# A decoder layer on one core: first x tiles turned in setup, stores that outlive the self block, a three-term first expert layer

## What was changed

In setup every load has its own semaphore, the identity is made first, and the first x tiles are turned and split there (class `Turned`) between the turning of the weights and their combination; the PSUM banks of the self block are opened ahead of setup. The waits for landed stores move from the end of the self block into SyncE's second turn of the cross block. The experts' first layer, one fp32 product before, is three fp32r products of high and low parts; VectorE makes these parts of the weights and the rows, and waits for the weights of the next expert first. The second layer is as it was.

```diff
+        mx, sc = C["mx"], C["sc"]
+        pq = [sc[0][:, k, :].rearrange("p (h d) -> p h d", d=P) for k in range(2)]
+        pu = sc[1][:, 0, 0:2 * DL].rearrange("p (a l) -> p a l", a=2)
+        pv = sc[1][:, 1, 0:KVS * D].rearrange("p (g d) -> p g d", d=D)
...
 
         @block.sync
         def _(sp):
-            sp.dma_start(wq[:], I["wq"]).then_inc(loaded_self, 16)
-            sp.dma_start(wku[:], I["wk_up"]).then_inc(loaded_self, 16)
-            sp.dma_start(wvu[:], I["wv_up"]).then_inc(loaded_self, 16)
-            sp.dma_start(wo[:], I["wo"].rearrange("(h p) n -> p h n", p=P)).then_inc(loaded_self, 16)
-            sp.dma_start(wkd[:], I["wk_down"]).then_inc(loaded_self, 16)
-            sp.dma_start(C["wvd"][:], I["wv_down"]).then_inc(loaded_self, 16)
+            sp.dma_start(wq[:], I["wq"]).then_inc(wq_in, 16)
+            sp.dma_start(wku[:], I["wk_up"]).then_inc(up_in, 16)
+            sp.dma_start(wvu[:], I["wv_up"]).then_inc(up_in, 16)
+            sp.dma_start(wkd[:], I["wk_down"]).then_inc(down_in, 16)
+            sp.dma_start(C["wvd"][:], I["wv_down"]).then_inc(down_in, 16)
+            sp.dma_start(wo[:], I["wo"].rearrange("(h p) n -> p h n", p=P)).then_inc(wo_in, 16)
             sp.dma_start(cq[:], I["Wq"]).then_inc(loaded, 16)
...
             pool.dma_start(C["xs"][:], I["x"][0].rearrange("(n p) d -> p n d", p=P)).then_inc(C["x_in"], 16)
+            pool.memset(C["ident"][:], 0.0).then_inc(consts, 1)
+            pool.wait_ge(consts, 1)
+
+            pool.affine_select(out=C["ident"][:], in_=C["ident"][:], compare_op=ALU.not_equal, fill=1.0, base=0,
+                               pattern=[[-1, P]], channel_multiplier=1).then_inc(consts, 1)
             pool.memset(zero[:], 0.0).then_inc(consts, 1)
             pool.memset(empty[:, :, 0:D + 1], 0.0).then_inc(consts, 1)
             pool.memset(empty[:, :, D + 1:ROW], 1.0).then_inc(consts, 1)
-            pool.memset(C["ident"][:], 0.0).then_inc(consts, 1)
             pool.memset(C["mask"][:], 0.0).then_inc(consts, 1)
             pool.memset(C["ones"][:], 1.0).then_inc(consts, 1)
             pool.memset(C["upper"][:], 0.0).then_inc(consts, 1)
             pool.iota(C["expert_u"][:], pattern=[[1, E]], base=0, channel_multiplier=0).then_inc(consts, 1)
-            pool.wait_ge(consts, 8)
-
-            pool.affine_select(out=C["ident"][:], in_=C["ident"][:], compare_op=ALU.not_equal, fill=1.0, base=0,
-                               pattern=[[-1, P]], channel_multiplier=1).then_inc(consts, 1)
+            pool.wait_ge(consts, 9)
 
             pool.affine_select(out=C["mask"][:], in_=C["mask"][:], compare_op=ALU.is_ge, fill=MASKED, base=0,
...
         @block.tensor
         def _(pe):
-            pe.wait_ge(consts, 11)
-            pe.wait_ge(loaded_self, 16 * 6)
+            pe.wait_ge(consts, 2)
+            pe.wait_ge(wq_in, 16)
             for h in range(HS):
                 t = pe.transpose(pq[h // 4][:, h % 4, :], wq[:, h * D:(h + 1) * D], C["ident"][:])
                 if h % 4 == 3:
                     t.then_inc(turned, 1)
+            pe.wait_ge(up_in, 32)
             pe.transpose(pu[:, 0, :], wku[:], C["ident"][0:DL, 0:DL])
             pe.transpose(pu[:, 1, :], wvu[:], C["ident"][0:DL, 0:DL]).then_inc(turned, 1)
+            first.turn(pe, C["xs"], C["ident"])
             pe.wait_ge(copied, 3)
             for h in range(HS):
                 t = pe.matmul(pa[:, h, :], wqT[:, h, :], upT[:, 0, :], start=True, stop=True)
             t.then_inc(combined, 1)
+            pe.wait_ge(wo_in, 16)
             for h in range(HS):
                 t = pe.matmul(pv[DL * (h % REP):DL * (h % REP) + DL, h // REP, :], upT[:, 1, :], wo[:, h, :],
...
             dve.tensor_copy(upT[:], pu[:]).then_inc(copied, 1)
+            first.low(dve)
+            dve.wait_ge(down_in, 32)
+            for c in range(4):
+                dve.wait_ge(down_high, 1 + c)
+                dve.tensor_tensor(C["wk_lo"][:, :, c * DL:(c + 1) * DL], wkd[:].rearrange("p (g l) -> p g l", l=DL),
+                                  f(C["wk_hi"][:, :, c * DL:(c + 1) * DL]), ALU.subtract).then_inc(low, 1)
             dve.wait_ge(combined, 1)
-            dve.wait_ge(loaded_self, 16 * 6)
             for c in range(2):
                 dve.wait_ge(high, 2)
                 dve.tensor_tensor(twice(C["aq_lo"], c), pa[:], f(twice(C["aq_hi"], c)), ALU.subtract).then_inc(low, 1)
-            for c in range(4):
-                dve.wait_ge(high, 3 + c)
-                dve.tensor_tensor(C["wk_lo"][:, :, c * DL:(c + 1) * DL], wkd[:].rearrange("p (g l) -> p g l", l=DL),
-                                  f(C["wk_hi"][:, :, c * DL:(c + 1) * DL]), ALU.subtract).then_inc(low, 1)
             dve.wait_ge(combined, 2)
             dve.tensor_copy(C["bo"][:], pv[:]).then_inc(low, 1)
...
             for k, name in enumerate(("ln_l_g", "ln_l_b", "ln_m_g", "ln_m_b")):
                 act.dma_start(C["gb"][:, k:k + 1], I[name].rearrange("(p a) -> p a", a=1)).then_inc(loaded, 16)
+            act.wait_ge(down_in, 32)
+            for c in range(4):
+                act.activation(C["wk_hi"][:, :, c * DL:(c + 1) * DL],
+                               wkd[:].rearrange("p (g l) -> p g l", l=DL), ACT.Copy).then_inc(down_high, 1)
+            first.high(act)
             act.wait_ge(combined, 1)
             for c in range(2):
                 act.activation(twice(C["aq_hi"], c), pa[:], ACT.Copy).then_inc(high, 1)
-            act.wait_ge(loaded_self, 16 * 6)
-            for c in range(4):
-                act.activation(C["wk_hi"][:, :, c * DL:(c + 1) * DL],
-                               wkd[:].rearrange("p (g l) -> p g l", l=DL), ACT.Copy).then_inc(high, 1)
 
 
...
             n, r = t.shape[0], k + self.n * again
             done.done(dve.tensor_scalar(o, t, self.mv[0:n, k, 0:1], self.root[0:n, r:r + 1], ALU.subtract, ALU.mult))
+
+
+class Turned:
+
+
+    def __init__(self, m, x_in):
+        self.x_in = x_in
+        self.xT = m.sb("xT", [P, T])
+        self.hi, self.lo = m.split("xTs", [P, T])
+        self.turned = Count(m.sem("x_turned"), 1, 0)
+        self.high_done = Count(m.sem("x_high"), 1, 0)
+        self.low_done = Count(m.sem("x_low"), 1, 0)
+        self.kept = Count(m.sem("x_kept"), 1, 0)
+
+    def turn(self, pe, xs, ident, b=0):
+        pe.wait_ge(self.x_in, 16 * b + 16)
+        for t in range(NT):
+            last = pe.transpose(self.ps[:, t * P:(t + 1) * P], xs[:, t, :], ident[:])
+        self.turned.done(last)
+
+    def high(self, act, b=0):
+        self.turned.now(act, b, 1)
+        self.high_done.done(act.activation(self.hi[:], self.ps, ACT.Copy))
+
+    def low(self, dve, b=0):
+        self.high_done.now(dve, b, 1)
+        self.low_done.done(dve.tensor_tensor(self.lo[:], self.ps, f(self.hi[:]), ALU.subtract))
+        self.kept.done(dve.tensor_copy(self.xT[:], self.ps))
 
 
...
@@ -581,14 +613,9 @@
                     sp.dma_start(C["vals"][b].rearrange("(s x) p k c -> x s p k c", x=2)[x, :, x * DH:x * DH + TAIL, FULL, :]
                                  .rearrange("s p c -> p s c"),
                                  vout[TAIL * b:TAIL * (b + 1), n % VOUTS, :].rearrange("p (s x c) -> p x s c", x=2, c=P)[:, x, :, :]
-                                 ).then_inc(v_kept[n % VOUTS], 16)
+                                 ).then_inc(tail_kept[min(b, 1)], 16)
             x1_done.now(sp, B - 1, NT)
             sp.dma_start(C["x1all"][:, B - 1, :, :], x1[:]).then_inc(x1_kept.sem, 16)
-
-            sp.wait_ge(stored, 16 * SETUP_STORES)
-            x1_kept.now(sp, B - 1, 16)
-            for k in range(VOUTS):
-                sp.wait_ge(v_kept[k], 16 * (len(range(k, B * FULL, VOUTS)) + (2 * B if k == n % VOUTS else 0)))
 
         @block.tensor
...
                     o_done.before(sp, j, 1, 2)
+                    if first:
+                        for k in range(VOUTS):
+                            sp.wait_ge(C["v_kept"][k], 16 * len(range(k, B * FULL, VOUTS)))
+                        sp.wait_ge(C["tail_kept"][0], 32)
                     for x in range(2):
                         sp.dma_start(v[x][:].rearrange("p k c -> p (k c)"),
                                      C["vals"].rearrange("b s p k c -> (b s) p (k c)")[bass.ds(j - 1 + x, 1)]
                                      .rearrange("s p c -> p (s c)")).then_inc(v_in[x], 16)
+                    if first:
+                        sp.wait_ge(C["tail_kept"][1], 32 * (B - 1))
+                        sp.wait_ge(C["x1_kept"], 16 * B)
 
             sp.dma_start(C["wout"][:], I["Wout"].rearrange("(s p) n -> p s n", p=P)).then_inc(C["wout_in"], 16)
-            turns(sp, load)
+            turns(sp, load, lambda j, s, u: load(j, s, u, first=True))
...
-        xeT = [m.sb(f"xeT{s}", [P, CAP]) for s in range(2)]
+        xeT_hi, xeT_lo = zip(*(m.split(f"xeT{s}", [P, CAP]) for s in range(2)))
+        wf_hi, wf_lo = zip(*(m.split(f"wf{s}", [P, FF]) for s in range(2)))
```

(108 more changed lines are left out.)

## What the kernel has to compute

```python
x = _layernorm(x + self_attn(x, wq, wk_down, wv_down, wk_up, wv_up, wo))       # 8 heads, 2 kv heads, 32 latent dims
x = _layernorm(x + cross_attn(ctx, x, ...))                                    # 16 heads of 64, keys: ctx and x
# experts: two of eight per token, at most 640 rows each
h = gelu(einsum('ecd,edf->ecf', exp_batches, c_fc))                            # 128 -> 512
exp_out = einsum('ecf,efd->ecd', h, c_proj)                                    # 512 -> 128
x = _layernorm(x + combine(exp_out, weights))
```

## The kernel as it stood

| what | value |
|---|---|
| median of 3 runs | 960.45 us (960.02 to 961.88) |
| profiled execution: its own time, span | 960.5 us, 958.7 us |
| granted TensorE clock, mean of the span | 0.942 |
| busy: PE, DVE, POOL, ACT | 828.1, 641.0, 521.2, 459.0 us |
| setup: end of its last operation (DVE, bo) | 19.35 us |
| the x1 store in the self block: issue ends; next block's first DMA issue | 254.65 us; 257.28 us |
| landing of a `wp` load in the expert block (median from issue) | 4.0 us |
| first product of expert 0; end of span | 849.87 us; 958.7 us |

### Its profile

How to read it: one execution, slowest core, us unless ns; L and a number is a source line. 1 busy time by engine, 2 the same in 40 slices (tenths; PEclk the granted TensorE clock), 3 DMA queues, 4 the chain that set the end, 5 groups by cost and what they waited for, 6 DMA issues and landing times. The chain is left out here.

```text
span 958.7 us, 16610 instructions
## 1 busy us (share of the span) xinstructions
PE 828.1 (86%) x5488; PEld 505.9 (53%) x5488; DVE 641.0 (67%) x1061; ACT 459.0 (48%) x638; POOL 521.2 (54%) x363
## 2 busy tenths in 40 slices
PE   3777898986699999999999999999999988159980
PEld 3545565654456555655565555555555435147860
DVE  1656878676468788878887888788878547412325
ACT  1453656563456555555555565556565513113321
POOL 4121222120087868686868787778777814725452
PEclk9978999998899999999999999999999999569995
DMA  6990122222701110111011001101110010114324
GB/s 207 250 207 17 44 87 75 57 71 77 210 7 56 55 37 18 55 55 32 23 55 55 21 33 55 55 20 35 55 55 9 25 44 26 53 45 131 99 68 131
DMA packets 78394, 64.89 MB, mean 68 GB/s; under 512 B 5138, under 2 KB 66506, under 8 KB 78232
## 3 DMA queue, kind: packets, MB, share of 16 engines
q1 hardware_dynamic: 72632, 57.28, 21.4%
q0 software_dynamic: 3040, 6.11, 2.0%
q10 hardware_dynamic: 2688, 1.05, 0.4%
HBM read 35.59 MB, written 28.33 MB: 67 GB/s over the span
## 5 line engine op out<-in xcount | busy, mean ns | idle before, releaser
L1224 POOL TENSOR_TENSOR psum<-psum,probsx 128x1024 f32<-128x1024 f32 (+1 forms) x128 | 313.5, 2449 | 11.1
L402 DVE TENSOR_REDUCE halves<-mx 128x2 f32<-128x668 f32 x256 | 212.5, 851 | 72.3 <-PE mx L368 69.0
L1354 ACT ACTIVATE probsx<-sc 128x1024 f32<-128x1024 f32 x192 | 196.1, 1025 | 64.7 <-PE sc L1279 55.4
L1299 PE MATMUL sc<-probsx,v 128*64 128x512 f32 x640 | 154.8, 605 | 2.1 <-ACT probsx L1354 1.1
L1224 POOL TENSOR_TENSOR psum<-probsx 128x1024 f32<-128x1024 f32 x32 | 76.7, 2397 | 111.0 <-ACT probsx L1354 111.0
L1392 DVE RECIPROCAL rdenx<-denx 128x512 f32<-128x512 f32 x32 | 107.3, 3353 | 28.5 <-ACT denx L1364 28.5
L516 POOL TENSOR_SCALAR_AFFINE_SELECT probs<-probs 128x256 f32<-128x256 f32 x64 | 25.5, 410 | 138.6 <-ACT probs L895 138.6
L368 PE MATMUL mx<-ks,qs 64*128 64x334 f32 x512 | 84.1, 342 | 7.4 <-ACTq L238 7.4
L1299 PEld LDWEIGHTS sc<-probsx,v 128*64 128x64 f32 x640 | 39.3, 136 | 95.0 <-issue 69.6
L1273 PE MATMUL sc<-qs,ks 64*128 64x512 f32 x384 | 86.2, 441 | 0.4 <-ACT probsx L1354 0.4
L1277 PE MATMUL sc<-qs,ks 64*128 64x512 f32 x384 | 77.0, 392 | 0.0
(11 more groups left out here) (238 smaller groups left out, 1449.4 us busy)
## 6 DMA issues: line engine op xcount, KB each, us to landing
v<-vals SPq DMA_DIRECT2D x32, 384.0 KB, 3.6
vals<-vout SPq DMA_DIRECT2D x20, 512.0 KB, 3.3
w<-wpair SPq DMA_DIRECT2D x30, 256.0 KB, 3.9
xslots<-empty SPq DMA_DIRECT2D x16, 325.0 KB, 10.3
xe<-xslots SPq DMA_DIRECT2D x8, 325.0 KB, 3.3
yrows<-zero SPq DMA_DIRECT2D x4, 512.0 KB, 5.7
vals<-zero SPq DMA_DIRECT2D x4, 512.0 KB, 6.7
wf<-in_L_ffn_c_fc SPq DMA_DIRECT2D x8, 256.0 KB, 3.7
```

Source lines behind the costliest of these rows:

```text
L402: self.maxed.done(dve.tensor_reduce(self.halves[:, k, t, :], self.mx[k][:, :, 0:HALF], AX_X, ALU.max, negate=True))
L1224: summed.done(pool.tensor_tensor(psum[s][rows, :, :], probs[rows, :, 0, :] if c == 1 else psum[s][rows, :, :], probs[rows, :, c, :], ALU.add))
L1299: last = pe.matmul(o_ps[head[h], :], v[s][:, c, head[h]], probs[:, h, c, :], start=(c == 0), stop=(c == FULL - 1))
L1354: expd.done(act.activation(probs[rows, :, c, :], sc[c % 2][rows, :, :], ACT.Exp, scale=CROSS_SCALE))
```

## Timing with the edit

New time over old: 1.0044, so close to no change.

The kernel takes 965.89 us (median of 5 runs, 964.54 to 966.78) where the kernel before, beside it, took 961.26 us (960.02 to 963.59): a ratio of 1.0044, 95% interval 1.0025 to 1.0064. It is slower by 4.6 us. The profiled execution's span, from its first to its last instruction, is 962.6 us where it was 958.7.

The account below looks back on a forecast made before the run. The prediction took delays in three places, setup, self to cross and experts, to add up because each is passed on to the end. Sum: -7.4 -2.2 +10.8 +1.7 -1.0 = +1.9, so 962.5 us; range 954.5 to 970 us.

Parts of the forecast that it names:

- the term for the experts: Expert block: VectorE's wait for the next weights and its splits ahead of evictions make the period 11.6 us, plus 10.8 us.
- Setup: Before the key projection: transposes wait for wq alone, x is turned earlier, ending near 14.6 us, not 19.35; 7.4 us less.
- Self to cross: Between the last x1 store and TensorE's resumption: without the block's wait for landings, about 2.2 us go.
- The lower clock: Experts: idle of 2 to 3 us in each may lower the granted clock; slow side, range to 970 us, slower 0.53.
- Expert 0: First expert of the expert block: it starts and evicts later, plus 1.7 us.
- expert 7: Last expert of the expert block: it gains 1 us, as three terms cost less than the full-width product.
- The strongest way to the other side: Experts: weights land before rows are turned, only the longer split delays tiles, each about breaks even; near 953 us; faster 0.22.

## Afterwards

### Why the prediction was right, and which term was too small

The prediction was 962.5 us, slower than before; 965.89 us was measured (ratio 1.0044, interval 1.0025 to 1.0064). The direction and the mechanism were right. In part the closeness of the number is luck: the term for the experts was 3.2 us too small, and 2.0 us by which the stretches ahead of them happened to be shorter, which no term had, made up for some of it.

The main cause of the slowdown is the order on VectorE in the expert block. It waits for the next expert's weights and makes six splits ahead of the evictions for which TensorE's third output tile waits. From the turning of the first expert's rows to the end the trace has 126.4 us where it had 111.2, which outweighs the 11.2 us gained ahead of that. With the old expert block put back and all else as changed the kernel took 949.4 us; with only that wait and the two weight splits moved behind the third eviction, and all work kept, it took 952.5 us. The kernel before took 960.45 and 960.71 us beside these two.

- **Setup, forecast 7.4 us less.** It was said that TensorE would no longer wait for six loads and that x would be turned in setup, which would end near 14.6 us with the keys right behind. The first key projection went from 22.99 to 15.60 us, 7.39 us. That this agrees so closely is luck: in four other kernels that were run with the same setup it started at 15.66, 14.65, 14.62 and 15.75 us. VectorE ended setup's last computation at 13.59 us, but SyncE was still issuing its last load there (`wg`, the weights of the routing) until 14.37, and a block ends only when all engines have come to its end. In the two kernels that started the keys near 14.6 us SyncE was done by 12.73 and 13.42 us, ahead of VectorE. By these rows about 1 us of the gain hung on SyncE, which the prediction did not speak of.
- **Self to cross, forecast 2.2 us less.** It was said that the wait for landed stores would go from the end of the self block. From the end of the last store's issue to the cross block's first product it was 257.95 - 254.65 = 3.30 us and is 247.76 - 246.30 = 1.46 us, so 1.84 us. Two stretches that no term was for became 1.0 us shorter each: from the first keys to that store it was 231.7 us and is 230.7, and from the cross block's first product to the turning of the first expert's rows 589.5 and 588.5. In the same four kernels, whose blocks up to there are those of the changed kernel, the first took 230.1, 230.1, 230.7 and 231.9 us and the second 588.5 to 588.9 in three and 591.8 in the fourth, so neither is more than the spread.
- **Experts 1 to 6, forecast 10.8 us more.** It was said that issue and landing of the weights, the splits, and three tiles with their evictions would follow each other, with a period of 11.6 us. The four stretches named for it (1.2 us from the last eviction to the issue, 4.0 to the landing, 3.1 and 3) add up to 11.3. In the period of expert 1 the rows give 1.16, 4.37 with the issue, 3.01 from there to the third tile and 3.33 from it to the end of the last eviction, together 11.87. From the first product of expert 1 to that of expert 7 it was 58.85 us (861.98 to 920.83) and is 72.89 us (852.23 to 925.12): 14.0 us more. The periods of experts 1 to 4 took 11.70 us in the mean, those of experts 5 and 6 took 13.18 and 12.90: there the last three tiles took 4.57 and 4.58 us instead of 2.94, at the lower clock. That is 3.3 us by the tiles and 2.7 by the periods. The rest is some 11 us, about as forecast. The lower clock had been named only as a reason for the slow end of the range; that was the mis-sized term.
- **Expert 0, forecast 1.7 us more; expert 7, 1.0 us less.** From the turning of the first rows to expert 1 it is 15.99 us and was 14.51, 1.5 us more. Expert 7 and all behind it takes 37.48 us where it took 37.87, 0.4 us less. The three products of the first layer have a pitch of 0.15 us each, 0.44 us for the 0.55 of one fp32 product, but ScalarE's Gelu stands between the four parts of the layer: in experts 2 and 4 TensorE waited 1.28 us for it, where it had waited 1.09.
- **The strongest way to the other side** was that the weights land in time, which would give near 953 us. In the trace they land late, in all six periods. With the first layer's weights loaded one expert earlier it came to pass in the main: 955.4 us.

Neither the wait nor the splits alone make the whole loss. From the turning of the first expert's rows to the end the traces have 111.5 us with the old expert block, 112.5 with the wait added to it without splits or the three products, 116.7 with the splits and the products but early weights, and 126.4 with both. The medians go the same way: 949.4, 950.4, 955.4 and 965.9 us, the last from other runs, in which the kernel before took 0.8 us more. The two together cost more than their sum because they lie in one chain. TensorE can work about 1.8 us, two tiles, before it needs an eviction (16 of the 40 records that took 4.47 us without idle). With copies alone behind the landing TensorE stood idle 0.2 us at most in a second layer; with splits of 2.5 us behind it, 1.3 to 2.5 us in each of experts 1 to 6.

The Trainium skill's page "TensorE: Matmul & The Clock Gate", section "Architectural detail: the array is 16× 32×32, not 1× 128×128", says that ScalarE and VectorE take their queue strictly in order. The traces agree: the eviction of expert 1's first tile, a tile finished some 3 us earlier, ran at 861.01 us, behind a wait of 5.53 us for weights that it did not need.

Even with the order mended the three-product first layer won nothing here: from the turning of the first rows to the end it took 113.5 us, against 111.5 with the old expert block (one trace each). Whether another order or cheaper splits would win was not tried.

### What to carry to other kernels

An engine's program is a queue, and a wait for something needed later holds up everything behind it: put the work for the next round behind the evictions that the present round needs, not ahead of them. Price such a wait with what stands behind it up to the first thing another engine needs, since a landing and a chain of operations that would each be hidden can together be exposed. And when a change lets TensorE pause in every round, add the lower clock to the sum, as a term and not as a margin.

### What the runs showed of the hardware that was not expected

The granted clock fell in two of six periods with the same work. After idle times of 2.52, 1.37, 2.27 and 1.31 us in experts 1 to 4 the tiles that followed ran at full clock (2.94 us for three); after 2.23 and 1.96 us in experts 5 and 6 they took 4.57 and 4.58 us, and the clock of the first 2.6 us of them was 0.57 and 0.69, that is mostly at the lower of the two levels, 1.2 GHz. In experts 2 and 4 TensorE had also stood idle 1.28 us in the first layer. Longer idle times left the clock up and shorter ones were followed by its fall, so a single idle time does not tell whether the clock will fall, and no run here settles what does. The Trainium skill's page "TensorE: Matmul & The Clock Gate", section "What's actually happening", gives these two levels for an idle and a busy engine.

The copy of 128 x 512 fp32 elements into fp32r took 0.43 us on VectorE from SBUF and 0.68 us from PSUM (in the period of expert 1, at 858.40 and 858.75 us). The Trainium skill's page "VectorE: DVE Perf Modes", section "Why PSUM operands drop a tier", says that an operand in PSUM holds an fp32 operation to the slowest mode; the two times agree with it.
